# Moving projections and key and query turns between the heads of a two-batch attention and expert tower

## The chip, the cores and the metric

The kernel runs on one core of a Trainium2 chip. The metric is device time in microseconds (us) for one execution. Three timed runs of the kernel before gave 920.15, 923.62 and 923.8 us, so the median is 923.62 us.

## The reference

The input is x of shape (2, 1, 1024, 256): two sequences of 1024 tokens of width 256, all in float32. Three stages follow each other, and each has a residual sum except the first.

1. A token gate: tanh(x W1 + b1) W2 + b2, a softmax over an axis of length one, and x weighted by it.
2. Attention on the layer norm of that, with 16 heads and a causal mask. Keys and values come from a compressed row of 64 (with an RMS norm), queries from a compressed row of 128. A head has 16 content columns and 32 rotary columns for keys and queries, and 16 value columns.
3. A mixture of 8 experts of width 256 with two experts for each token, on the layer norm of the sum.

The part that the change touches is this:

```python
k_content = heads(kv_c @ W_kdec, HEAD_DIM)
v = heads(kv_c @ W_vdec, HEAD_DIM)
q_content = heads(q_c @ W_qdec, HEAD_DIM)
k_rope = _apply_rope(heads(x @ W_krope, ROPE_DIM), cos, sin)
q_rope = _apply_rope(heads(q_c @ W_qrope, ROPE_DIM), cos, sin)
q = jnp.concatenate([q_content, q_rope], axis=-1)
k = jnp.concatenate([k_content, k_rope], axis=-1)
scores = jnp.einsum('bhqd,bhkd->bhqk', q, k) * scale
attn = jax.nn.softmax(jnp.where(causal, scores, -inf), axis=-1)
out = jnp.einsum('bhqk,bhkd->bhqd', attn, v)
```

## The kernel before

`prepare` computes the gate, the norm and the compressed rows. `attention` takes the 32 heads (16 of each sequence) one after the other. `experts` projects the attention's output, adds it, routes and runs the experts. The change touches `attention` alone.

**Units of work.** Heads go in groups of four (`n`, 8 groups) and in pairs (`p`, 16 pairs). For each group the eight blocks of 128 tokens are projected: `project` (lines 502 to 514, written P0 to P7) makes rotary keys, queries and the compressed rows' keys and values of one block in the PSUM bank `prep`. ScalarE takes them out in three copies (`take_raw`, lines 688 to 701), and GpSimd applies the rotary tables (`arrange`, lines 475 to 489), which ends in `qk`. For each pair the keys and the queries are then turned to have their columns on the partitions: `turn_keys` (lines 522 to 531, A0 and A1 for the two halves of 512 tokens) and `turn_queries` (lines 533 to 537, B0 and B1). Each turn is four transposes into the same bank `prep`. ScalarE copies the result to a rounded high part (`high_keys`, `high_queries`, lines 703 to 711), and VectorE subtracts that from `prep` for the low part (`low_keys`, line 784, written a0 and a1, and `low_queries`, line 791, written b0 and b1). Since `prep` is one bank, `prep_free` (lines 494 to 500) lets TensorE write it again only when ScalarE has taken the last projection and VectorE the last turn.

**A head.** Twelve steps Y0 to Y11 (`beside`, lines 596 to 604) each do three products for the scores of head h and, interleaved, three for the row maxima of head h+1. Two of them (N0 and N1) run at the end of the head ahead. ScalarE takes exponentials of the scores (line 726), GpSimd masks the diagonal blocks (line 759), and VectorE takes maxima (lines 803 and 806). M0 and M1 (`turn_maxima`, lines 606 to 619) turn the maxima into rows: M0 is taken out by ScalarE (line 718), M1 by VectorE (line 834, `max_rows`). V0 to V3 (`values`) multiply probabilities and values. VectorE takes the result out (line 841, `take_output`), O0 (`turn_output`, line 640) turns it at the start of the next head, and VectorE divides it (lines 851 and 854, `divide`).

**What a step waits for.** A score step needs the sum rows of its half: Y4 to Y11 wait for `mrow2_ready`, which `max_rows` on VectorE gives after M1 (line 579). A maximum step of head h+1 waits for the turned keys and queries of that head's pair (`wait_maximum`, lines 554 to 559):

```python
t, ck, w = CH[BESIDE[x]]
pe.wait_ge(klo_ready, h // 2 * 2 + ck + 1)
pe.wait_ge(qlo_ready, h // 2 * 2 + t // 4 + 1)
```

Steps 0 to 3 have t from 0 to 3 and need the first half of the queries (b0) alone. Steps 4 to 7 have t from 4 to 7 and need the second half (b1). Steps 8 to 11 need the second half of the keys (a1) as well. When Y0 to Y11 of the second head of a pair run, their maxima are those of the next pair. The waits stand ahead of all six products of a step, the scores included.

**The order.** It is written out by hand, one string for each place of a head in its group of four (`ORDERS`, lines 392 to 397). `slot(h)` (lines 407 to 419) yields its events, leaves out A, B, a and b in the last pair and P in the last group, and all four engines walk through the same list: TensorE in lines 661 to 684, ScalarE in 737 to 750, GpSimd in 768 to 776, VectorE in 866 to 882. On ScalarE an A or a B is a high part, and a P is `take_raw`. On VectorE a and b are low parts, O is `divide`, the last V is `take_output`, M1 is `max_rows`, Y and N are maxima. On GpSimd a P is `arrange`, and Y and N are masks.

Of the kernel before, what the change touches and what calls it, by code (L numbers as in the profile page):

```python
# [367 lines left out]
def steps():  # L368
# [21 lines left out]


ORDERS = (
# [4 lines left out]
)  # L397


# [998 lines left out]
```

## Time and profile before

| | |
|---|---|
| median of three runs | 923.62 us |
| the profiled execution's own time | 924.84 us |
| its span, first to last instruction | 923.1 us |
| TensorE (PE) | 849.0 us busy, 92% |
| VectorE (DVE) | 551.8 us busy, 60% |
| ScalarE (ACT) | 397.4 us busy, 43% |
| GpSimd (POOL) | 254.0 us busy, 28% |
| attention's heads, first to last | 108.56 to 603.43 us of the span |

All times within the profile are microseconds from the start of the span, and durations of single instructions are in us too unless ns is written. A busy TensorE is not one at its peak, since the ends of matmuls are modelled and neighbours overlap. So the time of a step on TensorE is read here from the start of its first matmul to the start of the next step's first. An idle time in brackets with an arrow names what ended it.

### The profile page before, as it was taken

How to read it: one execution, taken by the hardware profiler on the slowest of the kernel's cores; microseconds unless marked ns; L12 is line 12 of the kernel's file. 1: busy time of each engine (PE TensorE's matmuls, PEld its weight loads, DVE VectorE, ACT ScalarE, POOL GpSimd, SP SyncE). 2: the span in 40 equal slices, each digit the busy share in tenths (PEclk: the TensorE clock that was granted, in tenths of full speed). 3: DMA queues.
4: the chain of work that ended last, by engine and by line, in shares of the span. 5: the costliest groups of instructions: out<-in, count | busy, mean ns of one | idle time of the engine just before them, and what ended most of it. 6: DMA issues, size and time to landing. Idle time of an engine off the chain costs nothing. (4 is left out here: it accounts for less than half of the span.)

```text
span 923.1 us, 20571 instructions
## 1 busy us (share of the span) xinstructions
PE 849.0 (92%) x7558; PEld 693.8 (75%) x7558; DVE 551.8 (60%) x1507; ACT 397.4 (43%) x886; POOL 254.0 (28%) x581
## 2 busy tenths in 40 slices
PE   5477899999999999999999999986979999999998
PEld 3356678777787777787777877774868888888887
DVE  0836556657657657566576577557674455545554
ACT  2132355545555555555455555444413233323332
POOL 1200055263281461552632811124101011011000
PEclk9587599999999999999999999997989999999999
DMA  8000000000000000000000000020020020020002
GB/s 254 8 0 1 1 2 1 2 1 2 2 2 2 1 2 2 2 1 2 2 2 2 1 2 2 2 83 1 1 69 1 1 69 1 0 68 0 0 0 91
DMA packets 16326, 15.87 MB, mean 17 GB/s; under 512 B 5488, under 2 KB 12912, under 8 KB 16240
## 3 DMA queue, kind: packets, MB, share of 16 engines
q1 hardware_dynamic: 16240, 14.69, 5.1%
q8 instruction: 58, 0.95, 0.4%
q14 instruction: 28, 0.23, 0.1%
HBM read 12.59 MB, written 2.10 MB: 16 GB/s over the span
## 5 line engine op out<-in xcount | busy, mean ns | idle before, releaser
L726 ACT ACTIVATE prob<-sc 128x512 f32<-128x512 f32 (+3 forms) x384 | 175.9, 490 | 138.8 <-PE sc L594 126.4
L803 DVE CUSTOM_DVE_ANT_0 mxp<-mxp,mask_qk 128x512 f32<-128x512 f32 (+3 forms) x256 | 121.3, 514 | 54.7 <-PE mxp L573 54.4
L569 PE MATMUL mxp<-khi,qhi 48*128 48x512 f32 (+3 forms) x384 | 146.8, 382 | 3.1 <-DVE qlo L791 1.5
L590 PE MATMUL sc<-qhi,khi 50*128 50x512 f32 (+3 forms) x384 | 145.2, 378 | 1.9 <-DVE qhi L834 1.7
L759 POOL TENSOR_SCALAR_AFFINE_SELECT prob<-prob 128x128 f32<-128x128 f32 x256 | 70.3, 292 | 267.8 <-ACT prob L726 265.7
L573 PE MATMUL mxp<-khi,qlo 48*128 48x512 f32 (+3 forms) x384 | 134.2, 350 | 0.0
L571 PE MATMUL mxp<-klo,qhi 48*128 48x512 f32 (+3 forms) x384 | 134.2, 349 | 0.0
L592 PE MATMUL sc<-qlo,khi 48*128 48x512 f32 (+3 forms) x384 | 132.8, 346 | 0.0
L594 PE MATMUL sc<-qhi,klo 48*128 48x512 f32 (+3 forms) x384 | 132.4, 345 | 0.0
L1219 DVE TENSOR_TENSOR hm<-sg,pc 128x512 f32<-128x512 f32 x64 | 43.8, 688 | 117.4 <-ACT sg L1141 117.4
L1141 ACT ACTIVATE sg<-pc 128x512 f32<-128x512 f32 x64 | 38.1, 598 | 167.1 <-PE pc L70 167.1
L806 DVE TENSOR_REDUCE pmax<-mxp 128x1 f32<-128x512 f32 x128 | 85.8, 687 | 38.6 <-PE mxp L573 38.3
L632 PE MATMUL acc<-prob,vst 128*32 128x128 f32 x2304 | 106.6, 277 | 0.0
L68 PE MATMUL pc<-yh,guh 128*128 128x512 f32 x256 | 100.9, 394 | 0.0
L69 PE MATMUL pc<-yl,guh 128*128 128x512 f32 x256 | 100.7, 393 | 0.0
L70 PE MATMUL pc<-yh,gul 128*128 128x512 f32 x256 | 100.2, 391 | 0.0
L590 PEld LDWEIGHTS sc<-qhi,khi 50*128 50x128 f32 x384 | 71.1, 185 | 28.3 <-issue 22.7
L632 PEld LDWEIGHTS acc<-prob,vst 128*32 128x32 f32 x2304 | 77.1, 109 | 18.1 <-issue 12.3
L979 POOL TENSOR_TENSOR gul<-gu,guh 128x1024 fp32r<-128x1024 f32 x8 | 19.1, 2382 | 219.5 <-ACT dnh L1118 219.5
L68 PE MATMUL pc<-dnh,hmh 128*128 128x256 f32 x256 | 73.4, 287 | 6.5 <-DVE h L1229 6.5
L569 PEld LDWEIGHTS mxp<-khi,qhi 48*128 48x128 f32 x384 | 72.6, 189 | 8.9 <-issue 4.6
L573 PEld LDWEIGHTS mxp<-khi,qlo 48*128 48x128 f32 x384 | 73.1, 190 | 5.4
(194 smaller groups left out, 1843.1 us busy)
## 6 DMA issues: line engine op xcount, KB each, us to landing
gu<-in_guT SPq DMA_DIRECT2D x8, 512.0 KB, 5.0
xT<-in_xT SPq DMA_DIRECT2D x4, 512.0 KB, 7.2
xin<-in_x SPq DMA_DIRECT2D x4, 512.0 KB, 10.0
dn<-in_dnT SPq DMA_DIRECT2D x8, 256.0 KB, 5.1
out_h<-h SPq DMA_DIRECT2D x4, 512.0 KB, 2.9
wkr<-in_W_krope SPq DMA_DIRECT2D x1, 512.0 KB, 5.2
wqx<-in_W_qrope SPq DMA_DIRECT2D x1, 256.0 KB, 5.5
wo<-in_W_o SPq DMA_DIRECT2D x1, 256.0 KB, 3.7
```

The costliest lines, as they stand in the source:

```text
L68: pe.matmul(out, sh, mh, start=first, stop=False)
L69: pe.matmul(out, sh, ml, start=False, stop=False)
L70: return pe.matmul(out, sl, mh, start=False, stop=last)
L569: pe.matmul(out, qhi[own, r, q], khi[own, r, keys], start=True, stop=False)
L571: pe.matmul(out, qhi[own, r, q], klo[own, r, keys], start=False, stop=False)
L573: pe.matmul(out, qlo[own, r, q], khi[own, r, keys], start=False, stop=True).then_inc(max_ps, 1)
L590: pe.matmul(out, khi[more, r, key], qhi[more, r, q], start=True, stop=False)
L592: pe.matmul(out, khi[own, r, key], qlo[own, r, q], start=False, stop=False)
L594: pe.matmul(out, klo[own, r, key], qhi[own, r, q], start=False, stop=True).then_inc(score_ps, 1)
L632: last = pe.matmul(acc[32 * i:32 * i + 32, c * P:(c + 1) * P], vst[:, n % 2, kt, j, :], prob[:, u, i * P:(i + 1) * P], start=(kt == 0), st ...
L726: act.activation(prob[:, u, lo:W], sc[u % BANKS][:, lo:W], ACT.Exp, scale=SCALE).then_inc(exp_done, 1)
L803: dve.tensor_tensor_reduce(out=chunk, in0=chunk, in1=mask_qk[:, W - w:W], scale=1.0, scalar=LOWEST, op0=ALU.add, op1=ALU.max, accum_out=ro ...
```

## The change

Only the four strings change. In heads 0 of a group four projections, both turns of the first halves and the second turn of the keys stand where two projections and all four turns stood. The second turn of the queries (B1, b1) moves to the next head, right after M1 and O0 and ahead of Y3. The other four projections stay in head 1, where six stood. Heads 2 and 3 have the same split of the turns (three and one) without projections. No event is added or removed, and every engine still does the same instructions.

```diff
 ORDERS = (
-    "Y2 M1 O0 A0 a0 Y3 Y4 Y5 B0 V0 b0 Y6 Y7 Y8 M0 P0 V1 A1 a1 Y9 Y10 Y11 B1 V2 b1 P1 V3 N0 N1",
-    "Y2 M1 P2 O0 Y3 Y4 Y5 P3 V0 Y6 Y7 Y8 M0 P4 V1 P5 Y9 Y10 Y11 P6 V2 P7 V3 N0 N1",
-    "Y2 M1 O0 A0 a0 Y3 Y4 Y5 B0 V0 b0 Y6 Y7 Y8 M0 V1 A1 a1 Y9 Y10 Y11 B1 V2 b1 V3 N0 N1",
-    "Y2 M1 O0 Y3 Y4 Y5 V0 Y6 Y7 Y8 M0 V1 Y9 Y10 Y11 V2 V3 N0 N1",
+    "Y2 M1 O0 P0 Y3 Y4 Y5 P1 V0 A0 a0 Y6 Y7 Y8 M0 P2 V1 B0 b0 Y9 Y10 Y11 P3 V2 A1 V3 a1 N0 N1",
+    "Y2 M1 B1 O0 b1 Y3 Y4 Y5 P4 V0 P5 Y6 Y7 Y8 M0 P6 V1 Y9 Y10 Y11 P7 V2 V3 N0 N1",
+    "Y2 M1 O0 Y3 Y4 Y5 V0 A0 a0 Y6 Y7 Y8 M0 V1 B0 b0 Y9 Y10 Y11 V2 A1 V3 a1 N0 N1",
+    "Y2 M1 B1 O0 b1 Y3 Y4 Y5 V0 Y6 Y7 Y8 M0 V1 Y9 Y10 Y11 V2 V3 N0 N1",
 )
```

## Rows read from the trace of the kernel before

**Rows 1.** The page, busy time of each engine

```profile
PE 849.0 (92%) x7558; PEld 693.8 (75%) x7558; DVE 551.8 (60%) x1507; ACT 397.4 (43%) x886; POOL 254.0 (28%) x581
```

**Rows 2.** Busy time by windows, one head each: heads 4 to 7, 30 and 0

```profile
core 0: us, PE busy (x) PEld busy (x) DVE busy (x) ACT busy (x) POOL busy (x), PEclk, DMA share, GB/s
172.85:190.69 17.84, 16.49 (x189) 13.03 (x188) 11.30 (x34) 9.69 (x24) 5.88 (x16) 1.00 0.01 2
190.69:209.75 19.06, 18.79 (x204) 15.55 (x204) 9.84 (x30) 10.05 (x32) 14.94 (x36) 1.00 0.01 2
209.75:223.99 14.24, 14.07 (x174) 10.98 (x173) 11.29 (x34) 8.37 (x18) 4.83 (x14) 1.00 0.01 2
223.99:236.31 12.32, 12.02 (x156) 9.41 (x156) 9.03 (x30) 6.04 (x14) 2.25 (x8) 1.00 0.01 3
...
580.02:592.21 12.19, 12.02 (x150) 9.37 (x149) 8.62 (x29) 6.08 (x14) 2.26 (x8) 1.00 0.02 3
108.56:127.29 18.73, 17.46 (x187) 13.71 (x187) 10.94 (x32) 9.61 (x23) 5.91 (x16) 0.93 0.01 2
```

**Rows 3.** Waits of TensorE, heads' stretch: us in total, times, longest us

```profile
PE prep L511 <- DVE qlo L791: 7.0, 7, 1.0
...
PE prep L530 <- ACT vst L700: 1.3, 7, 0.2
```

**Rows 4.** Timeline, end of head 4: start us, us, engine line, [idle <-releaser]

```profile
185.01 0.62 PE L536 MATMUL prep<-ident,qk 128*114 128x128 f32 x4
...
185.56 0.86 PE L632 MATMUL acc<-prob,vst 128*32 128x128 f32 x24
...
186.58 0.69 DVE L791 TENSOR_TENSOR qlo<-prep,qhi 114x512 fp32r<-114x512 f32 x1
...
187.42 0.68 PE L511 MATMUL prep<-wkr,xnT 128*128 128x128 f32 x4 [1.00 <-DVE qlo L791]
...
188.58 0.42 PE L632 MATMUL acc<-prob,vst 128*32 128x128 f32 x6
```

**Rows 5.** Timeline of TensorE, start of head 7

```profile
224.60 0.62 PE L618 MATMUL mxp<-ident,qk 128*114 128x128 f32 x4
225.06 0.38 PE L640 MATMUL acc<-ident,osb 128*128 128x128 f32 x2
225.37 0.33 PE L590 MATMUL sc<-qhi,khi 50*128 50x128 f32 x1
...
226.13 0.49 PE L590 MATMUL sc<-qhi,khi 50*128 50x512 f32 x1 [0.21 <-DVE qhi L834]
```

**Rows 6.** Timeline of VectorE, the same stretch

```profile
222.84 0.41 DVE L841 COPY osb<-acc 128x256 f32<-128x256 f32 x1
223.70 0.70 DVE L803 CUSTOM_DVE_ANT_0 mxp<-mxp,mask_qk 128x512 f32<-128x512 f32 x1 [0.44 <-PE mxp L573]
...
225.21 0.14 DVE L803 DVE_READ_ACCUMULATOR2_ANT pmax<- 128x1 f32 x1
225.38 0.69 DVE L834 CAST qhi<-mxp 50x512 fp32r<-50x512 f32 x1
226.11 0.21 DVE L851 RECIPROCAL rcp<-acc 128x8 f32<-128x8 f32 x1
226.35 0.29 DVE L854 TENSOR_TENSOR att<-acc,rcp 128x128 f32<-128x128 f32 x1
```

**Rows 7.** Timeline of all engines, start of head 6, with a turn of keys

```profile
211.03 0.60 PE L530 MATMUL prep<-ident,qk 128*114 128x128 f32 x4
211.56 0.33 PE L590 MATMUL sc<-qhi,khi 50*128 50x128 f32 x1
...
211.67 0.60 ACT L706 ACTIVATE khi<-prep 114x512 fp32r<-114x512 f32 x1 [0.94 <-PE prep L530]
...
211.95 0.44 PE L590 MATMUL sc<-qhi,khi 50*128 50x512 f32 x1
...
212.30 0.69 DVE L784 TENSOR_TENSOR klo<-prep,khi 114x512 fp32r<-114x512 f32 x1 [0.16 <-ACT khi L706]
```

## The prediction

> **What bounds the kernel now.** I read the page first: TensorE is busy for 849.0 of 923.1 us and no other engine for more than 60% [rows 1]. Then I cut the attention at the first matmul of Y2 of each head [rows 2]. The heads repeat by four: 17.84, 19.06, 14.24 and 12.32 us. A head without projections and turns costs 12.32 us in an odd place and 12.19 in an even one (head 30), and TensorE is busy for 12.02 of these. So a head costs what TensorE's list costs, plus the holes in it, and only holes can move. Last I looked for the holes. The list of waits shows one in each of seven heads, 1.0 us ahead of a projection, ended by the low part of queries (L791), and one of 0.2 ahead of a turn, ended by ScalarE's copy of a projection [rows 3]. The timelines show what lies around them [rows 4 to 7].
>
> **What the change takes away.** In head 4, B1 starts at 185.01 and the projection P1 can't have its bank until the low queries are done at 187.27; it starts at 187.42 after 1.00 idle [rows 4]. In the new order a value step or several Y steps always stand between two uses of the bank. That hole goes: 7 of 1.0 us. Projections 2 to 7 no longer crowd one head, so some of the short waits go too.
>
> **The unit prices.** A turn costs TensorE 185.56 - 185.01 = 0.55 us [rows 4], or 211.56 - 211.03 = 0.53 [rows 7]; I take 0.57, the end that leaves room for the step behind it. A projection costs 188.58 - 187.42 = 1.16 there [rows 4]. Head 5 has six of them and is 19.06 - 12.32 = 6.74 longer than head 7 [rows 2]. In head 7, Y3 takes 226.13 - 225.37 = 0.76, because Y4 waits for `max_rows` [rows 5], where in head 6, with a turn in front, it takes 211.95 - 211.56 = 0.39 [rows 7]. A projection in front covers that wait of 0.37 as well, and two short waits of 0.2 [rows 3] come on top (the one of that row, and an equal one that I assume between the projections themselves). So one projection costs (6.74 + 0.37 - 0.4) / 6 = 1.12. I take 1.12, and 1.16 as its upper end.
>
> **Head 2 of a group, and head 28.** A bare even head, 12.19, plus three turns of 0.57: 13.90, against 14.24: **-0.34**. It gains less than a whole turn, since A0 used to stand in the wait ahead of Y4, where it was nearly free, and now stands behind V0, where nothing waits.
>
> **Head 3, and head 29.** Here lies the cost. B1 now stands between M1 and O0, and its low part b1 must be done before Y4 starts, because Y4 makes the next pair's maxima of block 4. VectorE works in the order of the string: `max_rows`, then `divide`, then b1. I put this into head 7 as it was. M1 starts at 224.60, B1 at 225.06, O0 moves from 225.06 to 225.61 and ends 0.38 later at 225.99 [rows 5]. `max_rows` ends at 226.07 and the two instructions of `divide` at 226.64, with no delay from O0 [rows 6]. The high queries need 0.64 from B1's start and 0.60 on ScalarE, as in head 6 [rows 7], so they are there at about 226.30, ahead of VectorE. b1 runs from 226.66 to 227.35 (0.69, [rows 4]), and TensorE goes on 0.06 later, as it does after `max_rows` (226.07 to 226.13, [rows 5, 6]). Y4 starts at 227.41 and not at 226.13: 1.28 later. TensorE's own work up to there (B1, O0, Y3) would have ended at 225.61 + 0.31 + 0.39 = 226.31, so the hole is 1.10. The old wait for `max_rows` is inside it and is not paid twice.
>
> A second piece comes from the head before, which now ends in V3, a1, N0, N1. `take_output` ends at 223.25 and the first maximum starts at 223.70 [rows 6], a gap of 0.45; a1 needs 0.69. The maximum comes 0.24 later, and from there to 225.35 VectorE has no gap until `max_rows` starts 0.03 later [rows 6]. So `max_rows`, `divide` and b1 all move by about 0.2. Together an odd head loses 1.28 + 0.2 = **+1.48**: 13.80 against 12.32. The ends for the second piece are 0 and 0.24. Queued behind b1 on VectorE are the maximum of Y3 and the rows made from it; M0 needs these, some 5 us later, so nothing further is late.
>
> **Head 0.** 12.19, less 0.24 (the wait at Y4, 0.13 shorter in an even head, covered by P0), plus three turns (1.71), four projections (4.48) and what still waits for the bank: two copies of projections at 0.2 (P2 ahead of B0, P3 ahead of A1) [rows 3] and 0.1 for P3 behind b0 (a turn and its parts take 212.99 - 211.03 = 1.96 [rows 7], and about 1.9 of TensorE's work lies between). Sum 18.64 against 17.84: **+0.80**, for two more projections and one turn less.
>
> **Head 1.** 12.32 + 1.48 + 4 x 1.12 = 18.28 against 19.06: **-0.78**.
>
> **The sum.** A group changes by 0.80 - 0.78 - 0.34 + 1.48 = +1.16. Seven groups have projections: +8.1. In the last group only heads 28 and 29 change, by -0.34 + 1.48 = +1.14. In all **+9.3 us**. `prepare`, the first turns ahead of head 0 and the experts are as they were, and no DMA is moved. On the profiled execution that is 924.84 + 9.3 = 934.1 us, its span 932.4. The profiled execution lies 1.2 us above the median of the runs shown, so for the median I forecast 923.62 + 9.3 = **932.9 us**.
>
> **A rule on the clock.** In the heads' windows the granted clock is 1.00, the upper of its two levels (2.4 GHz), although each group has a hole of 1.0 us [rows 2, 3]. So the sum goes by the upper level throughout. The Trainium skill (TensorE: Matmul & The Clock Gate, section on HAM oscillation) says that holes in the stream of matmuls can drop the array to half its clock, and that a kernel can pay this at each hole. By that rule the sum would be larger by a price for each of the 15 new holes; the rival below works it out from rows.
>
> **The rivals.**
> *b1 does not bind* (faster). If b1 were done before TensorE gets to Y4 by itself, an odd head would lose 226.31 - 226.13 = 0.18 and not 1.48. A group would come to 1.16 - 2 x 1.30 = -1.44, all to 7 x -1.44 - 0.16 = -10.2, and the time to 913.4. This decides at b1's end: it has to be within 1.65 of M1's start, and the sum above has it at 2.75. For it speaks that ScalarE and VectorE are busy for 6.04 and 9.03 of 12.32 [rows 2]. Against it: `max_rows` alone ends 1.47 after M1's start [rows 5, 6]. Chance 0.05.
> *b1 goes as soon as its input is there* (no change). If neither `divide` nor a1 delayed it, b1 would end 0.46 + 1.96 = 2.42 after M1, Y4 would start at 2.48 against 1.53, an odd head would lose 0.95, and the sum would be 7 x (1.16 - 1.06) + 0.61 = +1.3: 924.9. Against it speaks the order of the string on VectorE. Chance 0.08.
> *GpSimd becomes late* (slower still). Its work beyond masks is (5.88 + 14.94 + 4.83 + 2.25 - 4 x 2.25) / 8 = 2.4 us for each projection [rows 2]. In head 1, V3 needs three masks that queue behind P6's arrangement, and these come out about level with V3. A wait of 0.5 in seven heads gives 3.5 more: 936.4. Chance 0.05.
> *The clock falls* in the new holes (slower still). Where the lower clock reached into head 0 (0.93 on average) it lost 18.73 - 17.84 = 0.89 [rows 2]; 15 times that is 13, so 946. Seven holes of 1.0 without a fall speak against it. Chance 0.02.
> *The change does nothing*: no, all engines read the same strings.
>
> **How the numbers follow.** The forecast has 0.80. My own bounds on it: without a1's piece and the short waits 0.4 and 0.5 less in a group, some 6 us; with projections at 1.16 and late masks some 5 us more; and the runs shown differ by 3.6. The range **927 to 937** leaves out the two faster rivals, the clock and the far ends. About 0.5% is what a measurement of this kernel can tell from no change, which is 4.6 us: slower means above 928.2. Slower: 0.80 + 0.05 + 0.02 = 0.87; no change 0.08; faster 0.05.
>
> **What would show it.** In the profile after, the waits of TensorE should have lost the seven of 1.0 on the low queries ahead of a projection, and gained 15 of about 1.1 at the first product of Y4 in odd heads, ended by L791, with L854 right ahead of L791 on VectorE. Odd heads without projections should take 13.8, even ones 13.9, heads 0 and 1 of a group 18.6 and 18.3. The forecast is wrong if Y4 of head 3 starts less than 2.2 after its M1, if head 0 costs over 19, or if the granted clock leaves 1.00 there.

## The result and the profile after

The changed kernel takes 937.14 us (median of four runs, 935.88 to 937.9) against 923.71 us for the kernel before in the same series. The ratio is 1.0153, with a 95% interval of 1.0126 to 1.018: slower by 13.4 us. The forecast was 9.3 us, and its range ended at 937.0, so the measured time lies just outside. The profiled execution took 937.9 us, its span 936.2 us against 923.1.

First the busy time of each engine on the page of the kernel after:

```profile
PE 854.3 (91%) x7558; PEld 698.5 (75%) x7558; DVE 550.7 (59%) x1507; ACT 398.9 (43%) x886; POOL 255.8 (27%) x581
```

The instructions are as many on every engine as in [rows 1]. The span has grown by 13.1 and TensorE's busy time by 5.3. So 7.8 of the new time are holes, and 5.3 are the same matmuls taking longer. Next the busy time by windows of the kernel after: heads 4 to 7 as in [rows 2], then heads 19 and 3, all heads together, and the rest of the span behind them.

```profile
core 0: us, PE busy (x) PEld busy (x) DVE busy (x) ACT busy (x) POOL busy (x), PEclk, DMA share, GB/s
175.25:193.87 18.62, 18.22 (x201) 14.70 (x200) 11.03 (x33) 10.47 (x29) 11.91 (x28) 1.00 0.01 2
193.87:212.10 18.23, 17.01 (x193) 14.13 (x192) 10.10 (x31) 9.32 (x27) 11.16 (x27) 1.00 0.01 2
212.10:226.16 14.06, 13.90 (x168) 10.59 (x168) 10.43 (x33) 7.88 (x17) 2.82 (x10) 1.00 0.01 2
226.16:239.91 13.75, 12.44 (x160) 9.93 (x160) 9.77 (x31) 6.64 (x15) 2.27 (x8) 1.00 0.01 2
420.02:433.69 13.67, 12.45 (x161) 9.93 (x160) 9.76 (x31) 6.63 (x15) 2.27 (x8) 1.00 0.01 2
160.05:175.25 15.20, 13.98 (x160) 10.92 (x160) 9.74 (x31) 6.62 (x15) 2.27 (x8) 0.89 0.01 2
108.35:618.76 510.41, 487.17 (x5566) 387.57 (x5564) 319.30 (x961) 265.85 (x642) 206.22 (x536) 0.98 0.01 2
618.76:936.20 317.44, 296.79 (x1686) 258.54 (x1686) 178.08 (x380) 105.93 (x178) 40.05 (x29) 0.98 0.09 28
```

The heads of a group take 18.62, 18.23, 14.06 and 13.67 (head 19; head 7 takes 0.08 more, as its Y4 starts that much later behind b1), where the forecast had 18.64, 18.28, 13.90 and 13.80. But head 3, which does the same as heads 7 and 19, takes 15.20, with a mean granted clock of 0.89. All heads together took 494.87 before (108.56 to 603.43) and take 510.41 now: 15.54 more.

Then the waits of TensorE in the kernel after (us in total, times, longest us):

```profile
PE sc L590 <- DVE qlo L791: 14.8, 13, 1.1
PE sc L590 <- DVE pmax L803: 2.5, 2, 1.2
```

The seven holes of 1.0 ahead of a projection [rows 3] are gone. In their place stand 15 holes of 1.1 to 1.2 at the first product of a step, 13 of them ended by the low queries, as forecast. The two put down to a maximum (heads 7 and 29) are taken as the same wait: VectorE had just done that maximum behind the low queries, and in the program Y4 waits for the low queries and not for this maximum.

The timeline of the start of head 11, an odd head, shows how one such hole comes about. It is to be read beside [rows 5, 6].

```profile
289.51 0.49 PE L590 MATMUL sc<-qhi,khi 50*128 50x512 f32 x1
...
289.62 0.42 DVE L841 COPY osb<-acc 128x256 f32<-128x256 f32 x1 [0.45 <-PE acc L632]
289.96 0.68 DVE L784 TENSOR_TENSOR klo<-prep,khi 114x512 fp32r<-114x512 f32 x1
...
290.56 0.69 DVE L803 CUSTOM_DVE_ANT_0 mxp<-mxp,mask_qk 128x512 f32<-128x512 f32 x1
...
291.46 0.62 PE L618 MATMUL mxp<-ident,qk 128*114 128x128 f32 x4
...
292.24 0.69 DVE L834 CAST qhi<-mxp 50x512 fp32r<-50x512 f32 x1
...
292.56 0.60 ACT L711 ACTIVATE qhi<-prep 114x512 fp32r<-114x512 f32 x1 [0.74 <-PE prep L536]
...
292.97 0.21 DVE L851 RECIPROCAL rcp<-acc 128x8 f32<-128x8 f32 x1
293.21 0.29 DVE L854 TENSOR_TENSOR att<-acc,rcp 128x128 f32<-128x128 f32 x1
...
293.42 0.68 DVE L791 TENSOR_TENSOR qlo<-prep,qhi 114x512 fp32r<-114x512 f32 x1
...
294.35 0.47 PE L590 MATMUL sc<-qhi,khi 50*128 50x512 f32 x1 [1.14 <-DVE qlo L791]
```

M1 starts at 291.46. VectorE then does `max_rows`, the two instructions of `divide` and b1, one behind the other. The high queries on ScalarE are done at 293.16, 0.26 before b1 starts. Y4 starts 2.89 after M1, where it was 1.53 in [rows 5].

The falls of the clock are the part that the forecast did not have. The windows around one of them in head 3, from Y4 on, show it (columns as above):

```profile
163.50:165.30 1.80, 1.76 (x20) 1.36 (x23) 1.14 (x5) 0.68 (x2) 0.00 (x0) 1.00 0.00 0
165.30:168.70 3.40, 3.40 (x28) 2.54 (x22) 0.77 (x2) 0.68 (x2) 0.00 (x0) 0.50 0.04 7
168.70:172.00 3.30, 3.30 (x44) 2.36 (x42) 2.04 (x5) 2.23 (x5) 0.29 (x1) 1.00 0.00 0
```

TensorE stood idle for 1.14 up to 163.54, then worked without a hole. At 165.30 the granted clock went from the upper of its two levels (2.4 GHz) to the lower one (1.2 GHz), and in that window TensorE has 28 matmuls against 44 in the next, which is no longer. Four odd heads have such a stretch: 3, 23, 25 and 29. They take 15.20, 15.18, 19.85 and 15.25 where their likes take 13.67 and 18.23, so they lose 1.53, 1.51, 1.62 and 1.58, together 6.2.

So of the 15.5 us in the heads 6.2 are the clock and 9.3 are the order. Outside the heads 2.4 come back: the rest of the span takes 317.44 against 319.67, and 0.2 lies ahead of the heads. The span grows by 13.1.

### The profile page after: what moved, and what is told of

Its sections match the earlier page's. It is cut to its first block and busy times, and to the rows that moved or that the text cites. A ratio compares the mean times of both kernels' runs of the same rounds, so it can differ in the third digit from the quotient of the medians.

```text
span 936.2 us, 20571 instructions
## 1 busy us (share of the span) xinstructions
PE 854.3 (91%) x7558; PEld 698.5 (75%) x7558; DVE 550.7 (59%) x1507; ACT 398.9 (43%) x886; POOL 255.8 (27%) x581
## 5 line engine op out<-in xcount | busy, mean ns | idle before, releaser
L632 PE MATMUL acc<-prob,vst 128*32 128x128 f32 x2304 | 110.0, 282 | 0.0
```

The costliest lines, as they stand in the source:

```text
L632: last = pe.matmul(acc[32 * i:32 * i + 32, c * P:(c + 1) * P], vst[:, n % 2, kt, j, :], prob[:, u, i * P:(i + 1) * P], start=(kt == 0), st ...
```

## The experiments

All of them change `ORDERS` or a few lines of the changed kernel. The theory was that an odd head waits at Y4 for the low queries, which are late on VectorE, and that the hole so made lets the clock fall in some heads. The rivals were that the falls have another cause, that VectorE's load and not the deadline costs, and that the projections cost too.

**TensorE kept at work in the hole (e1_fill).** Four products more in each odd head (`FILL` is 4), into the bank that Y4 overwrites.

```diff
 wait_score(h, u)
+if u == 4 and h % 2 and h + 1 < NH:
+    for _ in range(FILL):
+        own, r = rows(h % 2), h // 2 % 2
+        pe.matmul(sc[u % BANKS][:], khi[own, r, 0:P], qhi[own, r, W:2 * W], start=True, stop=True)
 if h + 1 < NH:
     wait_maximum(h + 1, u)
```

> The changed kernel, with four more products of 512 columns in each odd head, into the bank that Y4 is about to overwrite, between the wait for the sum rows and the wait for the low queries (15 times, so 60 products more; their results are overwritten). Theory: 9.1 of the 13.1 us in the profile are holes and moves of the order, and four stretches at the lower clock, right behind the hole at Y4, add 6.2. With TensorE at work in the hole Y4 starts when it did, the granted clock stays 1.00 through the heads, and the time is about 931 (929 to 933) although TensorE does more. Rival: the lower clock does not come from the holes; then it falls as often and the time stays at 937 or over. Second rival: the products are not hidden, 0.9 us in 15 heads: 950.

Measured: 931.21 us (930.63 to 931.45), ratio to the kernel before 1.0074 (1.0057 to 1.0091). The windows of this kernel's heads, then of the rest of the span:

```profile
107.80:609.63 501.83, 495.65 (x5626) 392.01 (x5624) 319.26 (x961) 265.69 (x642) 205.60 (x536) 1.00 0.01 2
609.63:928.90 319.27, 299.25 (x1686) 260.64 (x1686) 178.55 (x380) 105.56 (x178) 40.55 (x29) 0.97 0.09 28
```

With 60 products more the kernel is 5.9 us faster than the changed kernel, and the clock falls in no odd head. So the falls of the changed kernel come from the idle time in the hole. The 5.9 is not the price of the falls alone: the heads are 510.41 - 501.83 = 8.6 shorter, 6.2 of it the four falls and 15 x 0.15 = 2.3 an earlier Y4 (below), and the rest of the span is 1.8 longer. The timeline of TensorE at the start of head 7 of this kernel (with its own line numbers, L603 being the added products) shows the hole filled:

```profile
224.26 0.62 PE L623 MATMUL mxp<-ident,qk 128*114 128x128 f32 x4
...
225.85 1.14 PE L603 MATMUL sc<-qhi,khi 48*128 48x512 f32 x4
...
227.00 0.46 PE L591 MATMUL sc<-qhi,khi 50*128 50x512 f32 x1
```

Y4 starts 2.74 after M1, a little sooner than the 2.89 without the products.

**b1 ahead of divide (e2_b1_first).**

```diff
-"Y2 M1 B1 O0 b1 Y3 ..."
+"Y2 M1 B1 b1 O0 Y3 ..."
```

> The changed kernel with b1 ahead of O0 in the odd heads, so that VectorE does max_rows, low queries, divide. Theory (Y4 waits for the low queries, which wait for divide): b1 ends 2.42 and not 2.85 after M1's start, an odd head is 0.4 to 0.45 shorter (13.2 for head 7), 15 times that is 6.5, so 930 with four falls of the clock and 924 with none. Rival (divide does not count, b1 goes when its input is there): no change, 937.

Measured: 931.43 us (930.66 to 937.26), ratio 1.0096 (1.0062 to 1.0131). By windows, heads 5 and 7, and 25:

```profile
190.64:208.65 18.01, 17.01 (x192) 14.16 (x192) 10.08 (x31) 9.31 (x27) 11.15 (x27) 1.00 0.01 2
...
222.73:236.18 13.45, 12.46 (x160) 9.91 (x160) 9.77 (x31) 6.64 (x15) 2.25 (x8) 1.00 0.01 2
511.32:530.92 19.60, 18.61 (x193) 15.38 (x192) 10.09 (x31) 9.30 (x27) 11.16 (x27) 0.91 0.01 2
```

An odd head is 0.22 shorter, half of what I expected. Two rows of VectorE and TensorE in head 7 say why:

```profile
225.06 0.69 DVE L791 TENSOR_TENSOR qlo<-prep,qhi 114x512 fp32r<-114x512 f32 x1 [0.25 <-ACT qhi L711]
...
226.01 0.47 PE L590 MATMUL sc<-qhi,khi 50*128 50x512 f32 x1 [0.91 <-DVE qlo L791]
```

b1 ends at 225.75, and Y4 starts 0.26 later. So b1's end had been 0.2 earlier in the changed kernel than I took it to be, and the release was that much longer; the divide delayed b1 by 0.23 alone. Divide counts, but it is the small part. What holds b1 up is now its own input from ScalarE. The hole is 0.9, and the clock fell in one odd head of 15 in this profile.

**Keys and queries exchanged (e3_swap).** The second queries are turned at the end of the even head, the second keys in the odd head. In `high_keys` and `high_queries` the counts of turns that they wait for follow.

```diff
-"... P3 V2 A1 V3 a1 N0 N1",  "Y2 M1 B1 O0 b1 Y3 ..."
+"... P3 V2 B1 V3 b1 N0 N1",  "Y2 M1 A1 O0 a1 Y3 ..."
```

> The changed kernel with keys and queries exchanged in the second halves: B1, b1 at the end of the even head, A1, a1 behind M1 and O0 of the odd one. The engines do as much as before at the same places; only the deadline differs, since the second keys are first needed at Y8 and the second queries at Y4. Theory: the hole at Y4 goes, 1.3 us in 15 heads, and with it the falls of the clock, 6.2: about 911 (909 to 914). Rival (VectorE's load at the start of an odd head costs, whatever the low part is for): 930 or over.

Measured: 908.17 us (906.42 to 910.3), ratio 0.9818 (0.9796 to 0.9839). By windows, heads 4 to 7:

```profile
170.47:189.10 18.63, 18.23 (x201) 14.73 (x200) 11.02 (x33) 10.47 (x29) 11.90 (x28) 1.00 0.01 2
189.10:206.01 16.91, 16.83 (x193) 14.01 (x192) 9.91 (x31) 9.31 (x27) 11.14 (x27) 1.00 0.01 2
206.01:220.09 14.08, 13.92 (x169) 10.54 (x168) 10.44 (x33) 7.89 (x17) 2.81 (x10) 1.00 0.01 2
220.09:232.42 12.33, 12.24 (x161) 9.78 (x161) 9.56 (x31) 6.63 (x15) 2.25 (x8) 1.00 0.01 3
```

The time is a little below the 909 to 914 that I expected. The even heads are as in the changed kernel, the odd ones 1.32 and 1.34 shorter. VectorE does as much in the same places; only the deadline moved, from Y4 to Y8. This rules out VectorE's load as the cause, and shows that the turn of one half in the odd head is nearly free when nothing needs it soon: head 7 takes 12.33 with a turn, which stands where TensorE had waited for `max_rows` [rows 5], and took 12.32 without one [rows 2].

**The projections alone (e4_p_only).** All turns stay in even heads, projections are moved: three to head 0 and five to head 1, where the change has four and four. Within head 0 the two turns of the queries stand one value step later.

```diff
-"Y2 M1 O0 A0 a0 Y3 Y4 Y5 B0 V0 b0 Y6 Y7 Y8 M0 P0 V1 A1 a1 Y9 Y10 Y11 B1 V2 b1 P1 V3 N0 N1",
-"Y2 M1 P2 O0 Y3 Y4 Y5 P3 V0 Y6 Y7 Y8 M0 P4 V1 P5 Y9 Y10 Y11 P6 V2 P7 V3 N0 N1",
+"Y2 M1 O0 A0 a0 Y3 Y4 Y5 P0 V0 B0 b0 Y6 Y7 Y8 M0 P1 V1 A1 a1 Y9 Y10 Y11 P2 V2 B1 V3 b1 N0 N1",
+"Y2 M1 P3 O0 Y3 Y4 Y5 P4 V0 P5 Y6 Y7 Y8 M0 P6 V1 Y9 Y10 Y11 P7 V2 V3 N0 N1",
```

(The minus lines are those of the kernel before.)

> The kernel before with the projections alone moved: all four turns stay in heads 0 and 2 of a group, heads 2 and 3 are as before, three projections stand in head 0 and five in head 1, and the second queries' turn of head 0 goes behind V2. Theory: the hole of 1.17 ahead of the projection in head 0 goes and nothing takes its place: heads 0 and 1 of a group take 17.8 and 17.5, 1.5 less together, so about 913 (911 to 916). Rival (moved projections only move the waits): 923.

Measured: 914.02 us (913.38 to 915.39), ratio 0.9885 (0.9868 to 0.9901). By windows, heads 4 and 5:

```profile
172.56:190.59 18.03, 17.68 (x197) 14.13 (x196) 10.97 (x34) 10.39 (x27) 9.48 (x23) 1.00 0.01 2
190.59:208.03 17.44, 17.36 (x196) 14.45 (x196) 9.80 (x30) 9.37 (x29) 13.49 (x32) 1.00 0.01 2
```

Heads 4 and 5 take 35.47 together against 36.90 [rows 2]. So moving projections is worth some 10 us in this form, which is near that of the change and not the same. With 10.4 gained here and 13.4 lost by the whole change, the moves of the turns cost by difference more than twice that.

**Freer places for all (e5_slots).** On top of the exchange, A0 of head 2 goes back ahead of Y4, heads 0 and 1 have three and five projections, and B0 has other places:

```diff
+"Y2 M1 O0 P0 Y3 Y4 Y5 P1 V0 A0 a0 Y6 Y7 Y8 M0 P2 V1 Y9 B0 b0 Y10 Y11 V2 B1 V3 b1 N0 N1",
+"Y2 M1 A1 O0 a1 Y3 Y4 Y5 P3 V0 P4 Y6 Y7 Y8 M0 P5 V1 Y9 Y10 Y11 P6 V2 V3 P7 N0 N1",
+"Y2 M1 O0 A0 a0 Y3 Y4 Y5 V0 B0 b0 Y6 Y7 Y8 M0 V1 Y9 Y10 Y11 V2 B1 V3 b1 N0 N1",
+"Y2 M1 A1 O0 a1 Y3 Y4 Y5 V0 Y6 Y7 Y8 M0 V1 Y9 Y10 Y11 V2 V3 N0 N1",
```

> A version from what the first runs showed: second queries' turns in even heads, second keys' turns in odd heads behind M1, first keys' turn of head 2 back in the place ahead of Y4 where it is nearly free, three projections in head 0 and five in head 1, the uses of the bank spread wider. Theory (an odd or even head costs TensorE's list plus what waits at Y4 and at the bank): heads of a group 16.9, 18.1, 13.7, 12.3, together 61.0 against 61.9 of the run with keys and queries exchanged, so about 902 (900 to 905). Rival (the waits only move, to GpSimd's masks ahead of V3 or to the low queries at the end of the even head): 908 or over.

Measured: 907.01 us (905.34 to 914.86), ratio 0.9854 (0.9795 to 0.9913). The heads of a group come to 61.22, as expected; the total is 5 us above what I expected, and this series did not part it from the exchange.

**b1 still later (e6_b1_late).**

```diff
-"Y2 M1 B1 O0 b1 Y3 Y4 ..."
+"Y2 M1 B1 O0 Y3 b1 Y4 ..."
```

> The changed kernel with b1 behind the maximum of Y3 on VectorE, so that it comes about 0.75 later and the hole at Y4 in odd heads grows from about 1.2 to about 1.9. Theory (the hole is set by b1's end, and longer holes let the clock fall in more heads): 15 x 0.75 = 11 from the hole, and more than the 4 falls of the changed kernel, at up to 1.55 for each of 15 heads: 952 to 967. Rival (the falls do not depend on the hole's length): about 4 falls, 948. Second rival (b1's place on VectorE does not set Y4's start): 937.

Measured: 969.94 us (964.27 to 971.07), ratio 1.0491 (1.044 to 1.0541). The wait of TensorE in the heads, then the windows of heads 3, 5 and 7:

```profile
PE sc L590 <- DVE qlo L791: 27.2, 15, 1.9
```

```profile
162.79:180.20 17.41, 15.51 (x160) 11.97 (x160) 9.74 (x31) 6.61 (x15) 2.26 (x8) 0.80 0.01 1
...
198.82:219.31 20.49, 18.60 (x194) 15.46 (x193) 10.10 (x31) 9.33 (x27) 11.17 (x27) 0.92 0.01 2
...
233.39:249.27 15.88, 13.98 (x161) 10.70 (x160) 9.77 (x31) 6.64 (x15) 2.26 (x8) 0.89 0.01 2
```

The hole is 27.2 / 15 = 1.8 now, and the clock fell in all 15 odd heads. Twelve of them are 2.2 longer than without a fall in the changed kernel: 0.7 of hole and 1.5 of clock. In heads 3, 13 and 21 the lower clock lasted twice as long, and these are 3.7 to 3.8 longer. That is why the time lies above the 952 to 967 that I expected, which had one fall's price for each head. This rules out that b1's place doesn't matter and that the falls are unrelated to the hole.

**a1 earlier (e7_a1_first).**

```diff
-"... V2 A1 V3 a1 N0 N1"
+"... V2 A1 a1 V3 N0 N1"
```

> The changed kernel with a1 ahead of V3, so that on VectorE the second low keys come ahead of the take of the output and no longer delay the first maximum of the next pair. Theory: the second piece of my price of an odd head, 0.1 to 0.2, goes: odd heads at 13.5 to 13.6, 2 us in all, 935 with as many falls of the clock, and 1.55 less for each fall that does not occur. Rival (the piece is covered): 937.

Measured: 938.35 us (933.56 to 940.65), ratio 1.0158 (1.0108 to 1.0209). Head 7 takes 13.63 and an odd head with projections 18.24, against 13.67 and 18.23: no more than 0.04 came back. The rival is right. In the timeline of head 11 above, the maximum starts at 290.56, before a1 ends at 290.64, and 1.05 after N0's first product at 289.51; before it was 1.04 (222.66 to 223.70). So a1 delays nothing. The time did not drop to the 935 of the theory. Four odd heads had a fall in this profile too (3, 5, 21 and 23).

**The changed kernel again (e8_again).** No edit.

> The changed kernel once more, unchanged, for a second profile. Theory: odd heads without a fall of the clock take 13.7 and 18.2 again, and the falls come in some odd heads, 2 to 6 of 15, not the same ones, each adding about 1.5. Rival: the falls sit in the same four heads, so that something in these heads makes them.

Measured: 935.73 us in one run. Three of its odd heads (7, 25, 29) by windows:

```profile
225.44:239.12 13.68, 12.46 (x162) 9.91 (x161) 9.77 (x31) 6.64 (x15) 2.26 (x8) 1.00 0.01 2
516.15:535.99 19.84, 18.63 (x194) 15.43 (x192) 10.10 (x31) 9.32 (x27) 11.17 (x27) 0.91 0.01 2
577.83:593.08 15.25, 13.94 (x160) 10.78 (x160) 9.75 (x31) 6.64 (x15) 2.26 (x8) 0.89 0.00 1
```

Two falls this time, in heads 25 and 29; heads 3 and 23 had none. So the same head of the same program falls in one execution and not in another. That two heads were hit twice in two profiles is too little to tell whether a place is likelier than others.

**The two best once more, in the same rounds (e9_swap_again, e10_slots_again).**

> The version with keys and queries exchanged in the second halves once more, in the same rounds as the next one. Theory: 908, as in the first series, with heads of a group at 61.9.

> The version with the freer places once more, in the same rounds as the one before. Theory: its heads are 4 us shorter in all (61.2 a group against 61.9, and A0 of head 2 nearly free in eight groups), so the median is 3 to 5 below that of the other, about 904. Rival (the lower clock ahead of and behind the heads decides more than that): the two can't be told apart.

Measured: 913.62 us (910.37 to 914.83), ratio 0.9871 (0.9854 to 0.9888), for the exchange, and 907.97 us (905.48 to 914.18), ratio 0.9816 (0.9802 to 0.9829), for the freer places. Both are above what I expected, 908 and about 904. Side by side the freer places are ahead, and both beat the kernel before. The exchange has moved by 5 us against its first series, though; the windows of all heads and of the rest, first in the first series and then in this one, place that:

```profile
107.76:591.77 484.01, 477.98 (x5566) 380.97 (x5564) 316.40 (x961) 265.74 (x642) 205.50 (x536) 1.00 0.01 2
591.77:908.60 316.83, 296.21 (x1686) 258.42 (x1686) 178.29 (x380) 105.86 (x178) 40.02 (x29) 0.98 0.09 28
```

```profile
108.20:592.36 484.16, 478.13 (x5566) 381.44 (x5564) 316.31 (x961) 265.61 (x642) 205.51 (x536) 1.00 0.01 2
592.36:912.20 319.84, 299.18 (x1687) 260.45 (x1686) 178.14 (x380) 105.81 (x178) 40.01 (x29) 0.97 0.09 28
```

The heads take the same to 0.2. Behind them 3.0 are lost, at a lower mean clock. So what the rest of the kernel takes differs between these two executions of one version by half of what parts the two versions (5.7).

The profile of the freer places, its slowest run (914.18), holds one more low stretch, in the last head. The windows are head 30 with the start of head 31, and the rest of head 31:

```profile
564.50:578.79 14.29, 14.04 (x163) 10.92 (x161) 9.52 (x31) 7.31 (x17) 3.12 (x11) 1.00 0.01 3
578.79:594.71 15.92, 15.40 (x98) 10.77 (x97) 0.72 (x2) 4.15 (x9) 1.46 (x5) 0.50 0.00 0
```

Head 31 takes 18.0 here and 11.2 in e5_slots. It has no turn and no maxima of a next head, and ahead of the fall no hole at Y4 stands: TensorE was busy for 14.04 of 14.29. So a hole is not the only thing behind which the clock fell, and what made it fall there stays open.

## Why the prediction was wrong, step by step

**The clock: the step that failed.** The prediction let the sum go by the upper level throughout, because seven holes of 1.0 had shown no fall [rows 3], and it gave the clock a rival in which all 15 new holes fall or none, at a chance of 0.02. In the run 4 of 15 fell, at 1.5 to 1.6 each, where the rival's price was 0.89. That is 6.2 us. The price was too low because the lower clock reached only some 2.6 us into head 0 (0.93 on average over 18.73), where each of these falls lasts 3.4. One of the signs of being wrong that the prediction named came true: the clock left 1.00 in head 3. e1_fill, with TensorE at work in the hole and no fall, and e6_b1_late, with a longer hole and a fall in each odd head, show that the idle time is the cause. The Trainium skill (TensorE: Matmul & The Clock Gate, section on HAM oscillation) says that holes in the stream of matmuls can drop the array to half its clock and that a kernel can pay at each of them; the trace agrees, for 4 of 15 holes of 1.1 to 1.2 and for 15 of 15 of 1.8. The evidence that I set against a fall was too thin: if 4 holes in 15 fall, seven holes come out without a fall one time in nine ((11/15) to the seventh power is 0.11, taking those holes to be like these).

**The order: right in sum, in part by luck.** Without the four falls the heads lose 15.54 - 6.2 = 9.3, the forecast's figure. The mechanism is the forecast's, a hole at Y4 set by b1's end. But that the figures agree so closely is luck, since errors cancelled:

- Head 0, +0.80 forecast: 18.62 - 17.84 = +0.78. Head 1, -0.78 forecast: -0.83. The hole of 1.0 is gone as said.
- Head 2, -0.34 forecast: -0.18. A turn took 0.58 and not 0.57, and A1 now parts V2 from V3: these take 0.79 each in head 6, 1.58 together, where they took 1.45 side by side (589.43 to 590.88 in head 30 of the kernel before).
- The odd head's first piece, 1.28: b1 started 1.96 after M1 and not 2.06, since neighbours on VectorE overlap by about 0.08, and TensorE started 0.25 behind b1's end and not 0.06. Y4 comes 2.89 after M1, which is 1.36 later than before.
- The odd head's second piece, 0.2 for a1, isn't there (e7_a1_first). I read the gap behind `take_output` in a head where that copy started 0.18 behind N0's first product (0.11 in head 11 above), and took instructions on VectorE as if they followed without overlap, where a1 overlaps both neighbours by 0.08. Together the odd head lost 1.35 and not 1.48.

**The rest of the span: not in the sum.** I had it unchanged. It gave back 2.4 us, 2.2 of them behind the heads, where the mean clock was 0.98 after and 0.97 before. It moves by as much between runs of one kernel (e9_swap_again), so this too is luck: without it the time would have been some 2 us further from the forecast.

**The rivals.** That b1 doesn't bind is ruled out: e2_b1_first shows that even with b1 first the odd head loses 13.45 - 12.32 = 1.13. That it goes as soon as its input is there is ruled out too: in head 11 it starts 0.26 behind its input's end, and 0.23 of this go when divide no longer stands ahead of it (e2_b1_first). GpSimd's masks never ended a wait of TensorE.

## What to carry to other kernels

When work moves to a later place in a hand-written order, look up who needs its result first, and not only whether its resources are free there: a turn of the same size costs 1.3 us where the next step but one needs it, and next to nothing where its result is first needed several steps later. A move that does two things should be costed and run as two: here projections moved alone gained 10 us, and the moves of the turns took more than twice that. And price a hole in TensorE's work twice, once as idle time and once as a chance of a slower clock behind it.

## What was not expected of the hardware

The clock fell behind quite short holes, and not each time. By the profiles, per hole at Y4: a mean of 0.9 idle gave 1 fall in 15 odd heads (e2_b1_first); 1.1 to 1.2 gave 4, 2 and 4 (the changed kernel, e8_again, e7_a1_first); 1.8 gave 15 (e6_b1_late); none gave none (e1_fill, e3_swap). In the kernel before, seven holes of 1.0 gave none. Why one head falls and its like does not stays open, and so does the fall in the last head of e10_slots_again, which had no such hole ahead of it.

A wait ended by the low queries let TensorE start 0.25 us after their end in nearly every odd head, while a wait ended by `max_rows` let it start 0.06 after [rows 5, 6]. With products running in the hole (e1_fill) Y4 came 0.15 sooner, so a part of the 0.25 may be the restart from standing still; no run took it apart further.
